# Two fused attention layers on eight cores: the seam between them, the output pieces and the first gate put in another order

## The chip, the cores and the metric

The kernel runs on the 8 cores of one Trainium2 chip. Four images are shared by eight cores: two cores take the same image, both compute all of the first layer and the sums of the second, and each writes its own half of the output tokens. The cores don't talk to each other. The time is that of the whole launch in microseconds (us), set by the slowest core. A core has five engines that run side by side and wait for each other only on semaphores: TensorE (PE, matmuls into PSUM), VectorE (DVE), ScalarE (ACT), GpSimd (POOL) and SyncE (SP), which here issues every DMA.

## What is computed

Each image has 256 channels of 64 x 64 = 4096 tokens. The reference, cut to what matters (`_gn` is a group norm over 32 groups of 8 channels):

```python
# layer 0: x = x + L0(_gn(x))
z = mean * cfc[None, :, 0] + std * cfc[None, :, 1]      # statistics of each channel
s = xf * jax.nn.sigmoid(z)[:, :, None]                   # the gate
theta, phi, g = projections of s to 128 channels, each with a bias
attn = softmax(einsum('nci,ncj->nij', theta, phi), axis=-1)    # 4096 x 4096
nl = einsum('oc,ncl->nol', out_w, einsum('ncj,nij->nci', g, attn)) + out_b
out = s + nl
# layer 1: x = x + L1(_gn(x)), linear attention with 8 heads
q = softmax(q, axis=2) * scale; k = softmax(k, axis=3); v = v / n
out = einsum('bhde,bhdn->bhen', einsum('bhdn,bhen->bhde', k, v), q)
y = einsum('bchw,oc->bohw', out, w_out) + b_out
return (y - mean(y)) * rsqrt(var(y) + EPS) * g           # over the channels
```

## The kernel before, in words

Tokens lie along the free dimension in chunks of 512; a channel's 256 values are two tiles of 128 partitions. Most products are done as three passes: both operands are split into a high part (an fp32r copy, made by ScalarE) and a low part (the rest, by GpSimd or VectorE), and high x high, low x high and high x low are added in PSUM. A plain f32 matmul, which the trace records as two instructions, does the same in one call.

**The first gate.** The eight chunks of x are loaded one by one; VectorE takes `bn_stats` of each, ScalarE and GpSimd split it. `gate()` is then a chain of eleven small steps of VectorE with a grouping matmul of TensorE and five calls of ScalarE in it; its end, `ab`, scales the weights (`w_h` by ScalarE, `w_l` by VectorE), and then the projections start. TensorE runs `keep_clock` matmuls meanwhile, whose output nobody reads.

**The attention of layer 0** is cut into 128 cells of 128 queries x 1024 keys, and every engine walks the same steps s = 0 to 142 in an order written out by hand with lags. Cell n: `scores(n)` on TensorE at step n; `evac(n)` (copy and row maximum) on VectorE at n; `exp(n)` on ScalarE at n+4; `flip(n)` (32x32 transposes) on VectorE at n+5; `send(n)`, four DMAs that finish the turn from `cells` to `pT`; `prob_high` (ScalarE makes `ph`, step m+12) and `prob_low` (what remains stays in `pT`; GpSimd, for the last 12 VectorE); `weigh_high(m)` and `weigh_low(m)` on TensorE at m+14 and m+15, 8 and 4 matmuls of 256 columns. `ph` has two buffers, so `prob_high(m)` waits for `weigh_high(m-2)` and `prob_low(m-2)`. The last row of cells (124 to 127) has two steps for each cell. Eight weighings make a unit of 256 queries: `weigh(u)` multiplies it by the inverse sums `rb`, which come over TensorE (`inverse(u)`) and ScalarE (`inverse_copy(u)`); two units make a block, for which `out_high`, `out_low`, `output`, `residual_part` (gated x plus biases), `residual` and `x1_stats` follow.

**The seam.** The last block is done in two halves (`out_high_half`, `out_low_half`, `output_half`, `residual_half`). The weights of layer 1 are loaded by SyncE behind cell 125 (`WEIGHTS_AT`), into buffers 0 and 1 of the ring of cells, and split at steps 139 and 141 (`SPLIT_AT`). The first two of the blocks that layer 1 reads back (`load_x1`) and the statistics of all chunks must be there before `norm_columns()`, the second gate; then `k_proj(0)` starts the second layer.

**The output pieces.** At the end of layer 1 the 2048 tokens of the core go through five pieces: `y_prod(i)` (12 matmuls, six for each half o = 0 and 1, which are two banks), `square(i)` on ScalarE, `squares(i)` on VectorE, `var(i)` on TensorE, `inverse_deviation(i)` on ScalarE, and `z_and_y(i)`, four passes of VectorE. `var(i-1)` stands between the two halves of `y_prod(i)`.

## Time and profile before

| | us |
|---|---|
| median of 3 runs | 575.12 (574.26 to 632.73) |
| the profiled execution | 574.52 |
| its span on the slowest core (5) | 572.8 |
| spans of the eight cores | 567.5 to 572.8 |
| TensorE busy / VectorE / ScalarE / GpSimd | 533.7 / 467.2 / 392.8 / 342.9 |

The span runs from a core's first instruction to its last; the profiled execution is 1.7 us longer. A busy time is the union of an engine's instructions, so the engine that is busiest is only where to look first: what a change is worth is read from the stage that it touches. In a timeline row the bracket gives the idle time before the instruction and what ended it. The trace's PEclk is the clock that TensorE was granted, as a share of 2.4 GHz.

### The profile page before, as it was taken

To read this page: it belongs to the slowest core of one execution; us is meant where nothing else is said; L and a number is where in the kernel's file an instruction comes from. 1 tells how busy PE (TensorE), PEld (TensorE's weight loads), DVE (VectorE), ACT (ScalarE), POOL (GpSimd) and SP (SyncE) were. 2 spreads that over 40 slices of the span, in tenths; PEclk is the share of its full clock that TensorE was granted. 3 is DMA by queue.
4 is the path that set the end of the run, shared out by engine and by line. 5 is a ranking of instruction groups with operands and counts; after the bars stand their busy time and mean duration, and the time that the engine had idled before them with its cause. 6 is when DMAs were issued, how large, how long until landed. Compare 5 with 4: busy or idle time off the path is not lost. (4 is left out here: it accounts for less than half of the span.)

```text
span 572.8 us, 9344 instructions; the slowest of 8 cores (567.5 to 572.8 us)
## 1 busy us (share of the span) xinstructions
PE 533.7 (93%) x3288; PEld 476.3 (83%) x3288; DVE 467.2 (82%) x737; ACT 392.8 (69%) x602; POOL 342.9 (60%) x193
## 2 busy tenths in 40 slices
PE   0799999999999999999999999999998899999883
PEld 0677888999999999989999998999998889887762
DVE  4655889989799889879879988988978689788556
ACT  4434688878868877887877887787886445444453
POOL 6440018788978978978888897898850223333000
PEclk9999999999999999999999999999999799999998
DMA  8300688898888879878978878887778705322103
GB/s 228 102 2 0 205 259 190 209 230 197 201 201 228 226 172 251 227 164 238 233 176 233 223 194 206 216 232 175 227 213 200 242 3 82 64 38 48 27 19 128
DMA packets 114479, 96.06 MB, mean 168 GB/s; under 512 B 38272, under 2 KB 105472, under 8 KB 114432
## 3 DMA queue, kind: packets, MB, share of 16 engines
q1 hardware_dynamic: 114432, 95.46, 65.2%
q8 instruction: 26, 0.43, 0.3%
q14 instruction: 21, 0.17, 0.1%
HBM read 16.26 MB, written 8.39 MB: 43 GB/s over the span
## 5 line engine op out<-in xcount | busy, mean ns | idle before, releaser
L409 POOL TENSOR_TENSOR pT<-pT,ph 128x1024 fp32r<-128x1024 f32 x92 | 221.1, 2411 | 87.4 <-ACT ph L670 87.2
L861 DVE TENSOR_SCALAR_CACHE_REDUCE cells<-psA 128x1024 f32<-128x1024 f32 x128 | 154.3, 1206 | 35.2 <-PE psA L428 30.5
L871 DVE STREAM_TRANSPOSE cells<-cells 128x1024 f32<-128x1024 f32 x128 | 158.3, 1237 | 3.5 <-ACT cells L617 3.5
L670 ACT ACTIVATE ph<-pT 128x1024 fp32r<-128x1024 f32 x104 | 110.3, 1060 | 59.6 <-PE psO L515 43.6
L617 ACT ACTIVATE cells<-cells,nm 128x1024 f32<-128x1024 f32 x128 | 145.8, 1139 | 3.5 <-DVE nm L866 3.4
L513 PE MATMUL psO<-ph,gT_h 128*128 128x256 f32 x512 | 129.9, 286 | 3.2 <-ACT ph L670 3.2
L515 PE MATMUL psO<-ph,gT_l 128*128 128x256 f32 x512 | 129.2, 285 | 0.0
L513 PEld LDWEIGHTS psO<-ph,gT_h 128*128 128x128 f32 x512 | 98.6, 193 | 8.0 <-ACT ph L670 3.4
L424 PE MATMUL psA<-phi_h,th 128*128 128x512 f32 x256 | 103.2, 403 | 1.5 <-DVE phi_l L828 0.9
L515 PEld LDWEIGHTS psO<-ph,gT_l 128*128 128x128 f32 x512 | 98.6, 192 | 4.5
L428 PE MATMUL psA<-phi_l,th 128*128 128x512 f32 x256 | 100.5, 393 | 0.0
L425 PE MATMUL psA<-phi_h,th 128*128 128x512 f32 x256 | 100.0, 391 | 0.0
L524 PE MATMUL psO<-pT,gT_h 128*128 128x256 f32 x512 | 84.4, 287 | 0.0
L524 PEld LDWEIGHTS psO<-pT,gT_h 128*128 128x128 f32 x512 | 71.5, 192 | 0.0
L405 POOL TENSOR_TENSOR pT<-pT,ph 128x512 fp32r<-128x512 f32 x48 | 61.0, 1301 | 6.7 <-ACT ph L667 5.9
L428 PEld LDWEIGHTS psA<-phi_l,th 128*128 128x128 f32 x256 | 48.0, 188 | 11.4
L424 PEld LDWEIGHTS psA<-phi_h,th 128*128 128x128 f32 x256 | 48.1, 188 | 9.5 <-DVE phi_l L828 1.9
L425 PEld LDWEIGHTS psA<-phi_h,th 128*128 128x128 f32 x256 | 48.6, 190 | 6.1
L667 ACT ACTIVATE ph<-pT 128x512 fp32r<-128x512 f32 x48 | 27.7, 625 | 10.8 <-PE psO L515 9.0
L1157 POOL TENSOR_TENSOR l_t_l<-l_tf,l_t_h 128x1024 fp32r<-128x1024 f32 x7 | 16.7, 2389 | 26.7 <-ACT l_t_h L1367 26.7
L1163 POOL TENSOR_TENSOR l_qs<-l_qs,l_rq 128x512 f32<-128x512 f32 x8 | 8.4, 1049 | 30.5 <-DVE l_rq L1589 30.5
L384 POOL TENSOR_TENSOR x_l<-cells,x_h 128x1024 fp32r<-128x1024 f32 x8 | 18.7, 2363 | 12.6 <-DVE w_l L822 8.1
(200 smaller groups left out, 778.2 us busy)
## 6 DMA issues: line engine op xcount, KB each, us to landing
pT<-cells SPq DMA_DIRECT2D x512, 128.0 KB, 2.7
cells<-in_x SPq DMA_DIRECT2D x8, 512.0 KB, 10.1
xr<-in_x SPq DMA_DIRECT2D x7, 512.0 KB, 5.2
l_kT<-l_ke SPq DMA_DIRECT2D x28, 128.0 KB, 3.1
th_d<-th_out SPq DMA_DIRECT2D x6, 512.0 KB, 3.9
th<-th_d SPq DMA_DIRECT2D x6, 512.0 KB, 5.1
x_d<-xr SPq DMA_DIRECT2D x6, 512.0 KB, 4.0
l_xs<-x_d SPq DMA_DIRECT2D x6, 512.0 KB, 8.8
```

What stands on the lines that cost most here:

```text
L405: ins = pool.tensor_tensor(p, p.bitcast(F32), high.bitcast(F32), ALU.subtract)
L409: ins = pool.tensor_tensor(p, p.bitcast(F32), high.bitcast(F32), ALU.subtract)
L424: pe.matmul(out, lh, rh, start=start, stop=False)
L425: pe.matmul(out, ll, rh, start=False, stop=False)
L428: return pe.matmul(out, lh, rl, start=False, stop=stop)
L513: pe.matmul(psO[:, u % 2, 0:UNIT], self.gT_h[:, kt, :], self.ph[:, m % 2, i, :], start=(kt == 0), stop=False)
L515: ins = pe.matmul(psO[:, u % 2, 0:UNIT], self.gT_l[:, kt, :], self.ph[:, m % 2, i, :], start=False, stop=False)
L524: ins = pe.matmul(psO[:, u % 2, 0:UNIT], self.gT_h[:, kt, :], self.turned(u, kt), start=False, stop=(kt == L // P - 1))
L617: act.activation(self.cell(n), self.cell(n), ACT.Exp, bias=self.nm[:, r:r + 1], accum_out=self.den[:, u % 2, t, c:c + 1]).then_inc(self.ex ...
L670: ins = act.activation(self.ph[:, m % 2, :, :].rearrange("p k (a q) -> p a k q", q=QB), self.turned(u, at).bitcast(F32), ACT.Copy)
L861: ts_(self.cell(n), self.score_tile(n), 1.0, None, ALU.mult, ALU.max, accum_out=self.mx[:, r % 2, c:c + 1]).then_inc(self.evaced, 1)
L871: dve.transpose(self.cell(n), self.cell(n)).then_inc(self.flipped, 1)
```

## The change

1. **First gate.** The last chunk of x is loaded in two DMAs and its statistics are taken by halves. The wait for the weights is no longer ahead of the gate but in its middle. ScalarE starts `w_h` when `ab[:, 0]` is done, two small VectorE instructions earlier than before. The 18 idling matmuls between the grouping matmul and the projections become 2, and then one for each of the steps 3 to 11, each waiting for its step.
2. **The drain of layer 0** (steps 128 to 142). `flip` of cells 124 to 127 comes one step earlier. `out_high(6)` moves from step 128 to 129, `residual_part(6)` from 130 to 134, the gated last chunk (`last_residual_part`) from 126 to 138. The idling matmuls fall from 6 x 4 to 3 x 1.
3. **The seam.** The weights of layer 1 are loaded behind the last cell; `output_half` is a plain f32 matmul of `rb` by a new copy of the weights, `wout_f`, loaded ahead of them, so the high and low halves of `rb` are not made. `output_half(0)` moves from step 141 to 139, `residual_half(0)` ahead of the last `weigh`, its statistics behind it. The idling matmuls behind `output_half(1)` fall from 14 to 12 and those ahead of `k_proj(0)` from 6 to 4.
4. **The output pieces.** `var(i-1)` moves behind `y_prod(i)` for i above 1; the turn of the last q (`q_turn(LAST, 1)`) moves behind `y_prod(1)`; on ScalarE `square(i)` comes ahead of `inverse_deviation(i-1)`, except that `inverse_deviation(0)` stays ahead of `square(1)`; VectorE's `z_and_y(0)` moves ahead of `squares(1)`.

The diff, cut to its core:

```diff
-    LAST_AFFINE_AT, LAST_SUMS_AT = 126, 136
-    WEIGHTS_AT = CELLS - 3
-    SPLIT_AT = (139, 141)
-    HALF_HIGH_AT, HALF_LOW_AT, HALF_OUT_AT = 136, 137, 141
+    LAST_AFFINE_AT, LAST_SUMS_AT = 138, 136
+    SPLIT_AT = (140, 141)
+    HALF_OUT_AT = 139
+    NL_LAST_AT, AFFINE_LAST_AT = 129, 134
-    IDLING, IDLING_STEPS = 4, 6
+    IDLING, IDLING_STEPS = 1, 3
...
+    def flips(self, s):
+        early = [n for n in self.behind(s, self.FLIP_LAG) if n < CELLS - ROW_CELLS]
+        return early + [n for n in self.behind(s, self.EXP_LAG) if n >= CELLS - ROW_CELLS]
+    def steps_of(self, first, last):
+        return [first + b * BLOCK for b in range(NCK - 2)] + [last]
...
+        for h in range(2):
+            at = slice(h * UNIT, (h + 1) * UNIT)
+            sp.dma_start(self.x_raw(NCK - 1)[:, :, at], x_v[:, :, tokens(NCK - 1)][:, :, at]).then_inc(self.x_halves[h], 16)
...
         sp.wait_ge(sh.scored, CELLS)
+        sp.dma_start(self.wout_f[:], wout[:, :]).then_inc(self.wout_loaded, 16)
+        for n in range(CELLS - self.RING, CELLS - self.RING + 2):
+            sp.wait_ge(*self.sent(n))
+        load_weights()
         sp.wait_ge(sh.x1_stored, 16 * self.KEPT)
...
         def output_half(h):
+            pe.wait_ge(self.weighed, UNITS - 1 + h)
             if h == 0:
+                pe.wait_ge(self.wout_loaded, 16)
                 pe.wait_ge(self.rb_ready, UNITS)
                 pe.wait_ge(self.res_done, KT * (NCK - 1))
+            for k in range(KT):
+                pe.matmul(psM[:, k, h * UNIT:(h + 1) * UNIT], self.wout_f[:, k * P:(k + 1) * P], self.rb[:, h, :],
+                          start=True, stop=True).then_inc(self.out_mm, 1)
...
+        keep_clock(pe, psM[:, 0, 0:P], sh.grp[:], sh.ident[:], 2)
+        for n in range(3, self.STEPS + 1):
+            pe.wait_ge(self.step, n)
+            keep_clock(pe, psM[:, 0, 0:P], sh.grp[:], sh.ident[:], 1)
         pe.wait_ge(self.w_loaded, 80)
-        keep_clock(pe, psM[:, 0, 0:P], sh.grp[:], sh.ident[:], 18)
...
-        act.wait_ge(self.ab_ready, 1)
+        act.wait_ge(self.step, self.STEPS)
+        act.wait_ge(self.w_loaded, 80)
...
-        residual_half(0)
+            if s == self.HALF_OUT_AT + 1:
+                residual_half(0)
         weigh(UNITS - 1)
-        out_low_half(1)
+        half_stats(0)
         residual_half(1)
+        half_stats(1)
...
-                if i > 0 and o == 1:
-                    var(i - 1)
+                if i == 1 and o == 1:
+                    var(0)
...
+            y_prod(i)
             if i == 1:
                 q_turn(self.LAST, 1)
-            y_prod(i)
+            if i > 1:
+                var(i - 1)
```

VectorE in the drain of layer 0. STREAM_TRANSPOSE is a flip, `pT<-pT,ph` a `prob_low`, `rb<-psO,rb` a `weigh`, `l_xs<-psM,xr` a `residual`. Before, from the subtraction m = 116 to the first residual:

```order
L900 TENSOR_TENSOR pT<-pT,ph 128x8x128 [waits ph_ready]
L871 STREAM_TRANSPOSE cells<-cells 128x1024 [waits exped]
L900 TENSOR_TENSOR pT<-pT,ph 128x8x128 [waits ph_ready] x2
L871 STREAM_TRANSPOSE cells<-cells 128x1024 [waits exped]
L900 TENSOR_TENSOR pT<-pT,ph 128x8x128 [waits ph_ready] x2
L871 STREAM_TRANSPOSE cells<-cells 128x1024 [waits exped]
L900 TENSOR_TENSOR pT<-pT,ph 128x8x128 [waits ph_ready] x2
L892 TENSOR_TENSOR rb<-psO,rb 128x256 [waits rb_ready,pv_done]
L871 STREAM_TRANSPOSE cells<-cells 128x1024 [waits exped]
L925 TENSOR_TENSOR l_xs<-psM,xr 128x512 [waits out_mm,xr_ready]
```

and now, from the flips of cells 123 and 124:

```order
L879 STREAM_TRANSPOSE cells<-cells 128x1024 [waits exped] x2
L908 TENSOR_TENSOR pT<-pT,ph 128x8x128 [waits ph_ready] x2
L879 STREAM_TRANSPOSE cells<-cells 128x1024 [waits exped]
L908 TENSOR_TENSOR pT<-pT,ph 128x8x128 [waits ph_ready] x2
L879 STREAM_TRANSPOSE cells<-cells 128x1024 [waits exped]
L908 TENSOR_TENSOR pT<-pT,ph 128x8x128 [waits ph_ready] x2
L879 STREAM_TRANSPOSE cells<-cells 128x1024 [waits exped]
L908 TENSOR_TENSOR pT<-pT,ph 128x8x128 [waits ph_ready]
L900 TENSOR_TENSOR rb<-psO,rb 128x256 [waits rb_ready,pv_done]
L930 TENSOR_TENSOR l_xs<-psM,xr 128x512 [waits out_mm,xr_ready]
```

The last flip in each, that of cell 127, stood behind seven subtractions and the weigh; now it stands behind six and ahead of the weigh.

SyncE's queue over the last cells: a send is four DMAs `pT<-cells`. Before:

```order
L312 DMA pT<-cells 128x1x256 [waits flipped]
L312 DMA pT<-cells 128x1x256 x3
L1118 DMA l_wf<-in_wqkv 128x2x768 [waits cell_sent1,cell_sent0]
L1119 DMA l_wo<-in_wo 128x2x256
L312 DMA pT<-cells 128x1x256 [waits flipped]
L312 DMA pT<-cells 128x1x256 x3
L312 DMA pT<-cells 128x1x256 [waits flipped]
L312 DMA pT<-cells 128x1x256 x3
L353 DMA l_xs<-x_d 128x2x512 [waits x1_stored,scored]
L353 DMA l_xs<-x_d 128x2x512 x5
```

and now:

```order
L328 DMA pT<-cells 128x1x256 [waits flipped]
L328 DMA pT<-cells 128x1x256 x3
L328 DMA pT<-cells 128x1x256 [waits flipped]
L328 DMA pT<-cells 128x1x256 x3
L368 DMA wout_f<-in_wout 128x256 [waits scored]
L1127 DMA l_wf<-in_wqkv 128x2x768 [waits cell_sent1,cell_sent0]
L1128 DMA l_wo<-in_wo 128x2x256
L365 DMA l_xs<-x_d 128x2x512 [waits x1_stored]
L365 DMA l_xs<-x_d 128x2x512 x5
```

The loads of `l_wf` and `l_wo` have moved from ahead of the sends of cells 126 and 127 to behind them, and behind the new load of `wout_f`.

TensorE in the third output piece (six matmuls in each half), with `var(1)` (`l_ps<-l_ssq,omean`). Before:

```order
L1287 MATMUL l_ps<-l_q_h,l_mT_h 128x512 x2
L1287 MATMUL l_ps<-l_q_l,l_mT_h 128x512 x2
L1287 MATMUL l_ps<-l_q_h,l_mT_l 128x512 x2
L1272 MATMUL l_ps<-l_ssq,omean 128x512 [waits l1_turn_copied,l1_ss_ready]
L1287 MATMUL l_ps<-l_q_h,l_mT_h 128x512 x2
L1287 MATMUL l_ps<-l_q_l,l_mT_h 128x512 x2
L1287 MATMUL l_ps<-l_q_h,l_mT_l 128x512 x2
```

and now:

```order
L1296 MATMUL l_ps<-l_q_h,l_mT_h 128x512 x2
L1296 MATMUL l_ps<-l_q_l,l_mT_h 128x512 x2
L1296 MATMUL l_ps<-l_q_h,l_mT_l 128x512 x2
L1296 MATMUL l_ps<-l_q_h,l_mT_h 128x512 x2
L1296 MATMUL l_ps<-l_q_l,l_mT_h 128x512 x2
L1296 MATMUL l_ps<-l_q_h,l_mT_l 128x512 x2
L1281 MATMUL l_ps<-l_ssq,omean 128x512 [waits l1_turn_copied,l1_ss_ready]
L1296 MATMUL l_ps<-l_q_h,l_mT_h 128x512 [waits l1_z_ready]
```

`var(1)` has moved from between the halves to behind them.

## Rows read from the trace of the kernel before

**Rows 1.** Timeline of the first gate, core 5: start, duration, instruction, idle before it

```profile
20.02 0.60 DVE L775 BATCH_NORM_AGGREGATE mv<-bst 128x2 f32<-128x48 f32 x2 [0.33 <-DMA wout_raw<-in_wout]
...
21.58 5.63 PE L72 MATMUL psM<-ident,grp 128*128 128x128 f32 x36
...
25.00 1.13 ACT L726 ACTIVATE w_h<-w_raw,ab 128x384 fp32r<-128x384 f32 x2 [0.77 <-DVE ab L813]
...
25.66 1.15 DVE L822 SCALAR_TENSOR_TENSOR w_l<-w_raw,ab,w_h 128x384 fp32r<-128x384 f32 x2 [0.49 <-ACT w_h L726]
...
26.97 0.48 PE L434 MATMUL psO<-x_h,w_h 128*128 128x512 f32 x1
```

**Rows 2.** Timeline of VectorE over the seam of the layers, core 5

```profile
424.57 2.69 DVE L900 TENSOR_TENSOR pT<-pT,ph 128x1024 fp32r<-128x1024 f32 x1 [2.31 <-ACT ph L670]
...
428.34 2.33 DVE L900 TENSOR_TENSOR pT<-pT,ph 128x1024 fp32r<-128x1024 f32 x2
...
439.92 1.24 DVE L871 STREAM_TRANSPOSE cells<-cells 128x1024 f32<-128x1024 f32 x1
...
441.08 0.65 DVE L925 TENSOR_TENSOR l_xs<-psM,xr 128x512 f32<-128x512 f32 x1
...
446.32 1.27 DVE L65 BATCH_NORM_STATS2 bst<-l_xs 128x6 f32<-128x512 f32 x2
...
456.04 0.41 DVE L892 TENSOR_TENSOR rb<-psO,rb 128x256 f32<-128x256 f32 x1
...
459.30 0.66 DVE L1496 BATCH_NORM_AGGREGATE mv<-bst 128x2 f32<-128x54 f32 x2
```

**Rows 3.** Timeline over the seam of ScalarE, GpSimd and SyncE's queue, core 5

```profile
418.34 1.51 ACT L696 ACTIVATE x_last<-x_last,ab 128x512 f32<-128x512 f32 x2
...
444.02 1.06 ACT L670 ACTIVATE ph<-pT 128x1024 fp32r<-128x1024 f32 x1 [4.32 <-DMA pT<-cells]
...
422.53 1.30 POOL L394 TENSOR_TENSOR nl_l<-rb,nl_h 128x512 fp32r<-128x512 f32 x1 [1.59 <-ACT nl_h L684]
...
434.44 0.50 SPq L1118 DMA_DIRECT2D l_wf<-in_wqkv  x1
...
436.56 6.67 SPq L312 DMA_DIRECT2D pT<-cells  x7
```

**Rows 4.** Timeline of TensorE over the seam, core 5

```profile
421.30 1.05 PE L72 MATMUL psA<-ident,grp 128*128 128x128 f32 x8
...
445.13 0.58 PE L513 MATMUL psO<-ph,gT_h 128*128 128x256 f32 x1 [3.19 <-ACT ph L670]
...
460.89 0.28 PE L1293 MATMUL l_ps<-me,grp 128*128 128x4 f32 x2
...
464.61 0.40 PE L1203 MATMUL l_ps<-l_t_l,l_wh 128*128 128x512 f32 x1
```

**Rows 5.** Windows of core 5 and core 7 (last columns clock, DMA), core 7's wait

```profile
436.05:441.80 5.75, 5.75 (x49) 5.66 (x47) 4.95 (x7) 2.55 (x4) 0.00 (x0) 1.00 0.87 226
...
445.00:451.00 6.00, 5.87 (x27) 5.87 (x28) 5.18 (x8) 3.59 (x6) 0.00 (x0) 0.50 0.69 189
...
PE psO L513 <- ACT ph L670: 2.1, 1, 2.1
...
443.60:447.10 3.50, 3.50 (x20) 3.50 (x19) 3.50 (x7) 1.87 (x3) 0.00 (x0) 0.51 0.95 286
```

**Rows 6.** Timeline of TensorE in the output pieces, core 5

```profile
552.88 1.13 PE L1272 MATMUL l_ps<-l_ssq,omean 128*128 128x512 f32 x2 [0.71 <-DVE l_ssq L1603]
```

**Rows 7.** Groups by line, VectorE from 545 us, then its last instruction

```profile
L1616 DVE SCALAR_TENSOR_TENSOR l_xs<-l_z,pr,l_xs 128x512 f32<-128x512 f32 (+1 forms) x10 | 6.0, 642 | 0.2
...
L1610 DVE SCALAR_TENSOR_TENSOR l_z<-l_ps,l_bc,l_rstd 128x512 f32<-128x512 f32 (+1 forms) x10 | 6.0, 637 | 0.0
...
L1603 DVE TENSOR_TENSOR l_ssq<-l_sqr 128x512 f32<-128x512 f32 (+1 forms) x5 | 2.9, 586 | 7.7 <-ACT l_sqr L1420 7.7
...
569.34 0.88 DVE L1616 SCALAR_TENSOR_TENSOR l_xs<-l_z,pr,l_xs 128x256 f32<-128x256 f32 x2
```

More of the change, by code:

```diff
@@ L140, in __init__ @@
         self.x_last = sb("x_last", [P, KT, CK])
-        sb("x_last_pad", [P, 2, CK])
+        self.wout_f = sb("wout_f", [P, C])
+        sb("wout_pad", [P, 2 * CK - C])
         self.wout_h = sb("wout_h", [P, C], F32R)
@@ L176, in __init__ @@
         self.psM = ctx.enter_context(nc.psum_tensor("psM", [P, 2, CK], F32))
-        self.x_piece = [sem(f"x_piece{c}") for c in range(NCK)]
+        self.x_piece = [sem(f"x_piece{c}") for c in range(NCK - 1)]
+        self.x_halves = [sem(f"x_halves{h}") for h in range(2)]
         self.w_loaded = sem("w_loaded")
@@ L334, in sync @@
             send(n)
-            if n == self.WEIGHTS_AT:
-                for w in range(CELLS - self.RING, CELLS - self.RING + 2):
-                    sp.wait_ge(*self.sent(w))
-                load_weights()
             if n == 12:
@@ L413, in pool @@
             prob_low(m)
-            b, at = divmod(m - (self.NL_AT - self.LEAD), BLOCK)
-            if at == 0 and 0 <= b < NCK - 1:
-                out_low(b)
+            if m + self.LEAD in self.steps_of(self.NL_AT, self.NL_LAST_AT):
+                out_low((m + self.LEAD - self.NL_AT) // BLOCK)
     def pe(self, pe):
@@ L553, in output_half @@
         def output_half(h):
[L554 removed]
+            pe.wait_ge(self.weighed, UNITS - 1 + h)
             if h == 0:
+                pe.wait_ge(self.wout_loaded, 16)
                 pe.wait_ge(self.rb_ready, UNITS)
                 pe.wait_ge(self.res_done, KT * (NCK - 1))
[L558 removed]
             for k in range(KT):
[L560 to L567 removed]
+                pe.matmul(psM[:, k, h * UNIT:(h + 1) * UNIT], self.wout_f[:, k * P:(k + 1) * P], self.rb[:, h, :],
+                          start=True, stop=True).then_inc(self.out_mm, 1)
         pe.wait_ge(sh.consts, N_CONSTS)
[L570 to L571 removed]
+        pe.wait_ge(self.x_halves[0], 16)
+        keep_clock(pe, psM[:, 0, 0:P], sh.grp[:], sh.ident[:], 7)
         pe.wait_ge(self.step, 2)
@@ L709, in act @@
         for c in range(NCK):
-            act.wait_ge(self.x_piece[c], 16)
+            if c < NCK - 1:
+                act.wait_ge(self.x_piece[c], 16)
+            else:
+                for half in self.x_halves:
+                    act.wait_ge(half, 16)
             act.activation(self.x_h[c], self.x_raw(c), ACT.Copy).then_inc(self.xh_ready, 1)
@@ L731, in act @@
         for s in range(CELLS + self.LEAD):
-            b, at = divmod(s - self.NL_AT, BLOCK)
-            if at == 0 and 0 <= b < NCK - 1:
-                out_high(b)
+            if s in self.steps_of(self.NL_AT, self.NL_LAST_AT):
+                out_high((s - self.NL_AT) // BLOCK)
             for what, c in self.between(s - 1):
@@ L929, in x1_stats @@
             sh.chunk_stats(dve, b, self.x1_tile(b, xs)).then_inc(sh.stats, 1)
-        for c in range(NCK):
+        for c in range(NCK - 1):
             dve.wait_ge(self.x_piece[c], 16)
             sh.chunk_stats(dve, c, self.x_raw(c)).then_inc(sh.stats, 1)
+        for h in range(2):
+            dve.wait_ge(self.x_halves[h], 16)
+            at = slice(h * UNIT, (h + 1) * UNIT)
+            ins = sh.chunk_stats(dve, NCK - 1 + h, self.x_raw(NCK - 1)[:, :, at])
+        ins.then_inc(sh.stats, 1)
         dve.wait_ge(sh.consts, N_CONSTS)
-        dve.wait_ge(self.w_loaded, 80)
         gate()
@@ L947, in dve @@
                 g_low(i)
-            for n in self.behind(s, self.FLIP_LAG):
+            for n in self.flips(s):
                 flip(n)
@@ L1470, in act @@
             if i == 1:
+                inverse_deviation(0)
+            square(i)
+            if i == 1:
                 q_high(self.LAST, 1)
-            if i > 0:
+            if i > 1:
                 inverse_deviation(i - 1)
-            square(i)
         inverse_deviation(len(self.PIECES) - 1)
@@ L1685, in dve @@
             if i == 1:
+                z_and_y(0)
+            squares(i)
+            if i == 1:
                 q_low(self.LAST, 1)
-            squares(i)
-            if i > 0:
+            if i > 1:
                 z_and_y(i - 1)
```

47 lines of the change are left out of this document (12 added, 35 removed).

## The prediction

> **What bounds the kernel now.** I read the page first: TensorE is busy 93% of the span, so for most of the run its work sets the pace, and the change leaves that part alone. Then I read the timelines of the places that it touches, and asked at each what the next engine waits for. All times are core 5's, the slowest.
>
> In the first gate the projections start at 26.97, when the idling matmuls end [rows 1], although ScalarE began `w_h` at 25.00. In the drain of layer 0 a step costs TensorE 12 matmuls, 1.44 us (48 in 5.75) [rows 5], and four idling ones 0.8 to 1.05 more [rows 4]. It runs into a wait of 3.19 us that ends at 445.13 [rows 4], because ScalarE's copy for m = 124 waits 4.32 us for the cells [rows 3]: the send of cell 126 was issued at 436.56, behind the weights at 434.44 [rows 3]. Behind the wait the clock is half (0.50, 1.2 GHz) until 451 [rows 5]. The last `weigh` starts at 456.04, the second gate at 459.30 [rows 2]; its grouping matmul comes at 460.89 and the third matmul of `k_proj(0)`, which needs VectorE's low half, at 464.61 [rows 4]. In the output pieces `var(i)` waits for VectorE with half of `y_prod(i+1)` queued behind it [rows 6], so ScalarE, VectorE and TensorE take turns, and VectorE idles 7.7 us [rows 7].
>
> **First gate: -1.6 us.** The last chunk's statistics are bound by VectorE, not by the load; two halves cost one more fixed part of some 0.1 us. The wait for the weights, 0.33 us [rows 1], goes; the two nearly cancel, to -0.1. The start of `w_h`, 25.00, comes two small instructions earlier, so at 24.65, and is 0.57 us per half (1.13 for two), so the first matmul can start at 25.26 if the idling ones are out of the way. 18 of them took 5.63 us, 0.31 each [rows 1]; the new ones are bound to their steps, so the last is issued with step 11 and is out 0.2 to 0.4 later, at 25.0. The third matmul waits for `w_l`, which starts at 25.30 and takes 0.57 per half [rows 1]: 25.9; the sixth comes at 26.5. Before it came at 26.97 plus five of 0.23 = 28.1. I take -1.6; the ends are -0.1 (TensorE still late) and -1.7. All engines wait for this, so it reaches the end.
>
> **Drain of layer 0.** I walk the steps with the rows' durations, from 418.34, where everything still stands as before. Starts in a row are 0.05 to 0.1 closer than durations.
> - ScalarE no longer has the gated last chunk (1.51) at 418.34 [rows 3], nor `out_high(6)` ahead of the exp of cell 124. That exp must wait for the row maximum at 420.6 and ends at 422.2; the copies for m = 115, 116, 117 end at 421.1, 423.2, 424.7. GpSimd can start its last subtraction at 421.15, not 423.8, and end at 423.55.
> - VectorE then flips cells 123 and 124 (1.24 each [rows 2]) until 423.4 and is from there the engine in demand. A subtraction takes 1.17 (2.33 for two), but 2.69 when GpSimd is at work [rows 2]. GpSimd's `out_low(6)`, 1.30 [rows 3], now falls among them. I charge it in full: m = 116 ends at 424.7, m = 117 at 427.1.
> - From there VectorE never rests: flip 125, m = 118, 119, flip 126 (ends 431.7), m = 120, 121, flip 127 (ends 435.1), m = 122, `weigh` 0.35, `residual` 0.6, m = 123, `residual` 0.6, m = 124 (ends 440.0), statistics 1.2, m = 125 (ends 442.4), m = 126, 127 (ends 444.95). TensorE needs 1.44 a step and keeps up.
> - Cell 127 was flipped from 439.92 [rows 2]; now it is done by 435.1. Its send, which needs 2.3 us of issue and some 2.9 of landing (the median of these DMAs before), is there at 440, when ScalarE wants it. No wait for cells is left, and the weights, issued at 438, lie behind.
>
> The trace shows what GpSimd's overlap costs once, the 2.69. The Trainium skill (SBUF — State Buffer, "SBUF: two separate sides") says that VectorE with two SBUF inputs and GpSimd take a shared port in turns, the later one blocked for the whole instruction. By that rule the full 1.2 us stands; if the row were something else, the drain would be 1.2 us shorter.
>
> **The seam.** What is late next is `output_half(0)`. It stands in TensorE's queue at step 139, ahead of four groups of matmuls, and waits for `rb`, which ScalarE copies in step 140, behind m = 127. That copy starts when m = 125 is subtracted and the gated last chunk (1.51, now here) is done, at 442.7; it ends at 443.75 and `rb` at 444.05. TensorE had nothing else from 441.35: an idle stretch of 2.7 us. Then come two plain matmuls of 256 columns (half of the 512 columns' 1.13 [rows 6] each with its drain: 0.85 together), 12 + 12 + 4 matmuls (3.35), and the last `weigh` starts at 448.5 instead of 456.04.
>
> Behind it: five idling matmuls end at 449.3, the second output half needs 0.45 and 0.85 for its two results, and the residuals and statistics end at 451.45; before, the split into high and low halves by ScalarE and VectorE lay there. The second gate starts 7.85 us earlier than 459.30. Its grouping matmul waited for idling ones that were too many; with two fewer it comes at 452.75, 8.1 earlier, and `k_proj`'s third matmul, which waits for VectorE, 8.3 earlier than 464.61. The weights, which took 6.8 us to land, would be there at 445, split by 447 and their low halves (4.25 us of GpSimd) by 451, ahead of 455. Full clock throughout: **-8.3 us**.
>
> But 2.7 us is long. On core 7 a wait of 2.1 us was followed by 3.5 us at the half clock (0.51) [rows 5], on core 5 3.19 us by 6; on core 4 1.2 us by none. I therefore expect the clock to fall once more; the work behind the stretch is on the path, and 3.4 us at half rate is 1.7 us lost (6 us would lose 3). **-6.6 us** is the seam's likeliest value.
>
> **The output pieces: -3.7 us.** `y_prod(1)` no longer waits for the last q, and each `y_prod` runs through. The same walk, from the first `squares` at 546.95: `z_and_y(0)` 549.0 to 550.75, `squares(1)` to 551.5, q's low half to 552.1, `squares(2)` (its square ends at 553.9) to 554.6, `z_and_y(1)` from 555.3, and from there VectorE is without a gap: 2.8, 0.7, 2.8, 0.4, 2.8, 1.75, to 566.55. Its last instruction ended at 569.34 + 0.88 = 570.22 [rows 7]. VectorE's work, 6.0 + 6.0 + 2.9 [rows 7], is the same; of its 7.7 us idle some 4 stay. Ends: -2.5, if the last two `var` are late, and -4.2.
>
> **The sum.** -1.6 - 6.6 - 3.7 = -11.9, against the profiled execution's 574.52: **562.6 us**. That execution lies 0.6 below the median of 575.12, so I read it as typical. Two per cent, about what a measurement of this kernel can tell from no change, is 11.5 us, or 563.0.
>
> **The rivals.**
> 1. *The clock holds.* TensorE's pauses in the drain are short and the stretch of 2.7 us may be cut by an earlier copy. Then -8.3 counts in full: 560.9; without GpSimd's overlap as well, 559.7.
> 2. *The drain is paced by more than VectorE's sum.* The two `ph` buffers tie four engines together, and each hand-over that I took as free costs. With 0.15 us on each of 14 steps and a half clock of 6 us, 2.1 + 1.3 are lost: 566. The same comes if the first gate gives nothing.
> 3. *The idling matmuls were needed.* 21 of them go from the drain. If the clock fell at its beginning and stayed, the 14 steps from 421.3 on would take 2.88 us each on TensorE, with the output, the inverses and the half output some 5 more: the last `weigh` would start at 467, 11 later than now, the rest of the seam 1 later, and the gate and the pieces give back 5.3: 581. It decides from a pause near 2 us [rows 5] early in the drain; the walk shows none above 0.9.
> 4. *The change doesn't do what it says*: the cells wait behind another DMA, and the wait at 445.13 stays. Then only idling matmuls and the split fall out, some 2.5 us in the seam: 566.7.
>
> The Trainium skill (TensorE: Matmul & The Clock Gate, "Why this matters for your kernels") warns of idle gaps between bursts of matmuls, behind which the clock is back at half. Cores 5 and 7 agree; it speaks for the forecast over rival 1, and at its strongest for rival 3.
>
> **Chances.** Forecast 0.42, rival 1 0.23, rival 2 0.22, rival 4 0.10, rival 3 0.03. The forecast's own spread is 561.5 to 564. Faster by over 2% takes rival 1 and two thirds of the forecast, 0.51; slower by over 2% would be above 586, which only half of rival 3's tail reaches, 0.01; the rest is 0.48. The range goes from the cheap end of rival 1, 559.5, to the dear end of rivals 2 and 4, 567.5.
>
> **What would show it.** In the profile of the changed kernel: the first projection about 1.6 us earlier and no idling matmuls ahead of it; the copy for m = 124 waiting for VectorE and not for a DMA; one TensorE wait of 2 to 3 us ahead of the first `wout_f` matmul, with a half clock behind it; the last `weigh` some 30 us behind the last row maximum instead of 35.4; `y_prod` pieces unbroken and VectorE gapless over the last 11 us. The forecast is wrong if that wait is short, if a wait for cells remains, or if the weights reach GpSimd late.

## The result, and the profile after

The changed kernel took 568.48 us (median of 566.10, 568.14, 568.82 and 570.41), the kernel before 574.69 in the same session; the ratio is 0.9897, 95% interval 0.9857 to 0.9937. Run once more beside later kernels, it came to 0.9908 (0.9874 to 0.9941). So it is faster by 1%, or 6 us, where the prediction said 562.6 and 559.5 to 567.5: the median lies 1.0 above the range. The profiled execution took 566.1 us. Some executions are one to ten per cent longer, with a lower clock on cores of one die or both; the ratios compare the others (but one such of `changed_again`, 574.3, and one of `before_pe_shift`, 580.7, stayed in), and `changed_again`, where five of nine were such, has no median below.

The stages, read on all eight cores (mean, and the range in brackets), show where the 6.5 us of the mean span come from:

```
stage (start to start)                        before              after
first aggregation -> first projection         6.35 (5.8 - 7.0)    5.52 (5.3 - 5.8)
first projection -> last row maximum          393.0               392.9
last row maximum -> last weigh ("the drain")  33.1 (31.5 - 35.5)  31.5 (29.7 - 32.9)
last weigh -> second aggregation              3.4                 3.1
second aggregation -> first square (ScalarE)  86.8                86.6
first square (ScalarE) -> end of the span     27.0                23.5
span                                          569.8               563.2
```

The output pieces gave what was forecast, the first gate half of it, the drain a fraction. The rows below are core 0's, the slowest, unless another is named.

First gate, the timeline (as in [rows 1]):

```profile
20.16 0.66 DVE L782 BATCH_NORM_AGGREGATE mv<-bst 128x2 f32<-128x54 f32 x2
21.78 0.43 PE L583 MATMUL psM<-me,grp 128*128 128x4 f32 x2
22.07 3.68 PE L72 MATMUL psM<-ident,grp 128*128 128x128 f32 x22
22.25 0.16 DVE L792 COPY gs<-psM 128x4 f32<-128x4 f32 x1 [0.78 <-PE psM L583]
25.22 1.12 ACT L738 ACTIVATE w_h<-w_raw,ab 128x384 fp32r<-128x384 f32 x2 [0.50 <-DVE ab L818]
25.98 0.47 PE L449 MATMUL psO<-x_h,w_h 128*128 128x512 f32 x1 [0.23 <-ACT w_h L738]
```

The first projection now starts 0.76 behind `w_h` (on core 0 of before 1.32). It does so on all eight cores; before it was 0.76 to 1.97. But `w_h` itself came hardly earlier. On core 0 it is 5.06 behind the aggregation (4.98 before), because the grouping matmul starts 1.62 behind it instead of 1.21, after seven idling ones, and VectorE waits 0.78 for it. On the other seven cores `w_h` is 4.57 to 4.77 behind, where before it was 4.97 to 5.00.

The drain on ScalarE, and the two pauses of TensorE on the same core:

```profile
426.79 1.14 ACT L630 ACTIVATE cells<-cells,nm 128x1024 f32<-128x1024 f32 x1
...
430.90 1.06 ACT L683 ACTIVATE ph<-pT 128x1024 fp32r<-128x1024 f32 x1 [2.88 <-DMA pT<-cells]
431.86 0.36 ACT L691 ACTIVATE rb<-psM 128x256 f32<-128x256 f32 x1
...
436.62 1.06 ACT L683 ACTIVATE ph<-pT 128x1024 fp32r<-128x1024 f32 x1 [2.32 <-PE psO L530]
```

```profile
432.33 0.47 PE L439 MATMUL psM<-nl_h,wout_h 128*128 128x512 f32 x1 [3.50 <-issue]
...
447.16 1.10 PE L576 MATMUL psM<-rb,wout_f 128*128 128x256 f32 x4 [2.29 <-ACT rb L691]
```

The copy for m = 120 waits 2.88 us for **cell 124**. The copy of `rb` for the inverse stands behind it in ScalarE's queue, and for that TensorE waits ahead of the output of chunk 6: 3.50 us. (The trace names no releaser there, but the kernel lets this output wait for `rb_ready`, and it starts 0.11 behind the end of the copy.) It is the wait of [rows 3], moved from m = 124 and cell 126 to m = 120 and cell 124. Every core has it: 1.7 to 2.9 us for the cell, 2.4 to 3.5 on TensorE. The clock in windows (us, busy time of PE, PEld, DVE, ACT and POOL, granted clock, DMA share, GB/s), core 0:

```profile
430.00:432.00 2.00, 0.00 (x0) 0.00 (x0) 0.29 (x2) 1.10 (x2) 0.00 (x0) 1.00 0.85 201
432.00:434.00 2.00, 1.67 (x5) 1.38 (x6) 2.00 (x2) 2.00 (x3) 0.00 (x0) 0.67 0.89 199
434.00:436.00 2.00, 2.00 (x10) 1.81 (x9) 1.59 (x2) 0.30 (x2) 0.00 (x0) 0.50 0.27 65
436.00:440.00 4.00, 3.79 (x31) 3.58 (x30) 2.16 (x3) 3.38 (x5) 0.00 (x0) 0.99 0.59 133
```

Core 3, whose clock held, two us behind its pause:

```profile
432.00:434.00 2.00, 2.00 (x19) 2.00 (x18) 1.42 (x3) 1.31 (x2) 0.00 (x0) 1.00 0.48 127
```

Behind its pause core 0 runs at 1.2 GHz for 3.4 us, with 10 matmuls in two us where core 3 has 19. This fell on cores 0, 1, 4, 6 and 7, with pauses of 2.9 to 3.5, and not on cores 3, 5 and 2, with 2.4, 2.7 and 3.2. The second pause, 2.3 on all eight, was followed by another fall on cores 4 and 6.

The seam and the output pieces, VectorE:

```profile
451.64 0.42 DVE L900 TENSOR_TENSOR rb<-psO,rb 128x256 f32<-128x256 f32 x1 [2.91 <-PE psO L539]
...
454.74 0.66 DVE L1509 BATCH_NORM_AGGREGATE mv<-bst 128x2 f32<-128x54 f32 x2
...
542.16 0.42 DVE L1616 TENSOR_TENSOR l_ssq<-l_sqr 128x256 f32<-128x256 f32 x1 [0.64 <-ACT l_sqr L1431]
...
549.26 0.69 DVE L1616 TENSOR_TENSOR l_ssq<-l_sqr 128x512 f32<-128x512 f32 x1 [1.92 <-ACT l_sqr L1431]
...
560.91 0.88 DVE L1629 SCALAR_TENSOR_TENSOR l_xs<-l_z,pr,l_xs 128x256 f32<-128x256 f32 x2
```

From the first `squares` to the end of the last y it is 19.6 us; before, [rows 7] with the first at 546.95, 23.3.

### The profile page after: what moved, and what is told of

The parts are those of the page before. It is cut to its first block and busy times, and to the rows that moved or that the text cites. A ratio compares the mean times of both kernels' runs of the same rounds, so it can differ in the third digit from the quotient of the medians.

```text
span 564.4 us, 9212 instructions; the slowest of 8 cores (561.1 to 564.4 us)
## 1 busy us (share of the span) xinstructions
PE 525.6 (93%) x3222; PEld 467.0 (83%) x3222; DVE 466.0 (83%) x737; ACT 391.3 (69%) x600; POOL 343.5 (61%) x193
## 5 line engine op out<-in xcount | busy, mean ns | idle before, releaser
L539 PE MATMUL psO<-pT,gT_h 128*128 128x256 f32 x512 | 83.2, 284 | 0.0
L1172 POOL TENSOR_TENSOR l_qs<-l_qs,l_rq 128x512 f32<-128x512 f32 x8 | 8.4, 1049 | 30.5 <-DVE l_rq L1602 30.5
```

The source lines that it names most:

```text
L539: ins = pe.matmul(psO[:, u % 2, 0:UNIT], self.gT_h[:, kt, :], self.turned(u, kt), start=False, stop=(kt == L // P - 1))
```

## The experiments

Kernels of a group ran together on one chip, beside the kernel before. "Drain" is the mean of the cores in the profiled execution, "falls" the cores with a half clock in it.

```
kernel                us      ratio (95% interval)      drain  range        falls
before                574.7                             33.1   31.5 - 35.5  5
changed               568.5   0.9897 (0.9857, 0.9937)   31.5   29.7 - 32.9  5
changed_again                 0.9908 (0.9874, 0.9941)   32.3   29.6 - 34.2  7
order_only            565.7   0.9841 (0.9823, 0.9859)   29.8   28.5 - 32.6  3
fetch_later           567.9   0.9863 (0.9832, 0.9893)   32.3   31.0 - 34.1  8
filled                566.8   0.9854 (0.9833, 0.9876)   30.5   29.4 - 32.1  0
all_three             564.9   0.9829 (0.9809, 0.9848)   29.7   29.0 - 30.2  0
code_shift            568.8   0.9887 (0.9858, 0.9917)   33.2   29.6 - 35.7  7
order_shift_fill      564.1   0.9813 (0.9796, 0.9830)   29.4   28.9 - 30.0  0
idling_back           567.1   0.9865 (0.9845, 0.9884)   32.5   31.7 - 33.4  4
tail_only             570.4   0.9926 (0.9909, 0.9943)   32.8   31.6 - 34.5  4
pe_shift              568.0   0.9886 (0.9867, 0.9905)   31.4   29.6 - 32.6  7
order_peshift_fill    564.2   0.9821 (0.9808, 0.9834)   29.3   28.9 - 29.8  0
gate_only             574.2   0.9994 (0.9985, 1.0002)   34.8   33.4 - 35.7  6
gate_pe_shift         573.7   1.0000 (0.9990, 1.0009)   34.2   32.1 - 36.1  7
before_pe_shift       574.7   1.0029 (1.0001, 1.0058)   34.3   32.5 - 35.7  6
order_peshift_fill2   563.1   0.9813 (0.9798, 0.9828)   29.2   28.9 - 29.6  0
order_peshift         563.6   0.9822 (0.9807, 0.9837)   29.6   28.8 - 30.7  3
```

A drain is read from one execution of each kernel. The changed kernel's two gave 31.5 and 32.3, so a difference of under 1 us between two drains says little by itself.

**Is it the cell, the clock or VectorE?** Core 0's SyncE in the changed kernel:

```profile
408.26 8.27 SPq L328 DMA_DIRECT2D pT<-cells  x11
416.58 0.60 SPq L345 DMA_DIRECT2D xr<-in_x  x1
417.22 15.88 SPq L328 DMA_DIRECT2D pT<-cells  x24
```

The transfers are issued without a break from 408 to 433 us, 0.66 apart (15.88 / 24), four to a cell. Cell 124 was transposed by 422.3, its four were issued from 425.1 to 427.6 and the last landed at 430.8. The Trainium skill (Perfetto Trace Analysis, "What 'DMA-bound' means") counts an issuing engine whose track is solid with transfers as a bound of its own, beside the DMA engines; these rows agree. Theory A is that the queue costs, B that only the clock fall does, C that VectorE paces the drain anyway.

order_only:

```
-        for n in range(CELLS):
+        for n in (*range(CELLS - 5), CELLS - 4, CELLS - 5, *range(CELLS - 3, CELLS)):
```

> The changed kernel with one difference: SyncE sends cell 124 ahead of cell 123 (both have been transposed by the time its queue is free; 124 is wanted first, by the copy for m = 120). Theory A (queue): in the drain all eight cores wait 1.7 to 2.9 us for cell 124 because SyncE issues its transfers back to back and is 2 to 2.8 us behind the transposition; this goes through to the end. Then ScalarE's wait for that cell falls under 0.5 us, TensorE's pause ahead of the output of chunk 6 from 2.4-3.5 to about 1 us, part of it (0.8 to 1.1) comes back as a wait for cell 125, and the stretch from the last row maximum to the last weigh falls from 29.7-32.9 (mean 31.5) to 29-31 (mean 30.0); device time about 1.5 under the changed kernel's. Theory B (clock): the wait itself is hidden and only the half clock behind it costs: no change on the cores without a fall (29.7 to 30.6 stay), 1.4 to 2.5 less on the others. Theory C (VectorE's sum and the hand-overs pace the drain): the stretch stays within 0.5 us of 31.5.

```profile
427.63 1.06 ACT L683 ACTIVATE ph<-pT 128x1024 fp32r<-128x1024 f32 x1
...
432.37 1.06 ACT L683 ACTIVATE ph<-pT 128x1024 fp32r<-128x1024 f32 x1 [1.33 <-DMA pT<-cells]
```

On core 5 the copy for m = 120 no longer waits, that for m = 122 waits 1.33 for cell 125. On the six cores where cell 124 was in time TensorE's first pause is 0.7, and none of them has a fall there. The time fell by 2.8 us. Theory A holds, with one correction: on cores 0 and 2 cell 124 was still late. And the path now leads through cell 125: on the four cores without a fall that had cell 124 in time, the waits for cell 125 are 1.2, 1.3, 1.5 and 2.4 us, and the drains 28.5, 28.6, 28.8 and 29.7, which is 27.3 plus that wait.

fetch_later (the fetch of chunk 6 was issued behind cell 120):

```
-    STORE_AT, FETCH_AT, FETCH_LAST_AT = 36, 40, 114
+    STORE_AT, FETCH_AT, FETCH_LAST_AT = 36, 40, 125
+    FETCH_SIX_AT = 124
...
+            if n == self.FETCH_SIX_AT:
+                fetch_x(self.KEPT)
```

> The changed kernel with one difference: the two fetches of x that stand in SyncE's queue behind cells 120 and 114 stand behind cells 124 and 125, so nothing but cells is ahead of cell 124. One issue is 0.60 to 0.65 us of the queue. Theory A: cell 124 lands 0.65 us earlier if only the nearer fetch counts, 1.3 if the queue never catches up; the wait falls from 1.7-2.9 to 0.5-2.2, the stretch from the last row maximum to the last weigh by 0.65 to 1.3, and by 1.4 more where a clock fall goes with it. Theory B: no change on cores without a fall. Theory C: no change.

Cell 124 was issued sooner behind the last row maximum (4.9 us instead of 5.8 on core 0), but the mean wait for it stayed at 2.3. The tile's view on core 5, its four issues alone:

```profile
L329 SPq DMA_DIRECT2D pT<-cells x4: 543/590/601, 423.5 to 425.4; - x4
...
DMA to landing us min/median/max: 2.6/2.7/4.1
```

The slowest transfer took 4.1 us (up to 5.1 on core 7). Part of it is what delays cell 124 in the changed kernel too (below), and the fetch now lies right behind the cell on the same DMA engines and ahead of cell 125. All eight cores had a fall. A miss: what the issue gave, the landing took back.

filled:

```
+            if s == self.OUT_AT + (NCK - 2) * BLOCK:
+                keep_clock(pe, psA[:, 1, 0:P], sh.grp[:], sh.ident[:], 8)
             if at == 0 and 0 <= b < NCK - 1:
                 output(b)
             if s == self.HALF_OUT_AT:
+                keep_clock(pe, psA[:, 1, 0:P], sh.grp[:], sh.ident[:], 7)
                 output_half(0)
```

> The changed kernel with 8 idling matmuls ahead of the output of chunk 6 and 7 ahead of the first output half, where TensorE waits 2.4 to 3.5 and 2.3 us on every core. They take about 0.26 us each, so they lie inside the waits but for 0.5 us at most. Theory A: the wait for cell 124 stays at 1.7 to 2.9, the clock holds at 2.4 GHz on all cores between 415 and 450, and the cores that had a fall (0, 1, 4, 6, 7) lose it and with it 1.4 us for one fall, 2.5 for two: the stretch from last row maximum to last weigh is 29.7 to 31 on all, mean 30.4; device time 1 to 2 us under the changed kernel's. Theory B: the same with every core at 29.7. If falls do not depend on these pauses, they stay and nothing is won, or up to 0.5 us lost.

No core has a fall, although the waits for cell 124 are as long, on core 4 longest of all:

```profile
431.43 1.06 ACT L686 ACTIVATE ph<-pT 128x1024 fp32r<-128x1024 f32 x1 [4.18 <-DMA pT<-cells]
```

This run gives the price list of the drain. With w the wait for cell 124, the drains are 30.8, 30.1, 30.6, 29.4, 32.1, 30.2, 30.5, 30.5 for w = 2.8, 2.1, 2.7, 1.5, 4.2, 2.3, 2.6, 2.5: **28.0 + w** within 0.2 on every core. The cores of the changed kernel without a fall lie on the same line (w = 2.6, 1.7, 2.1: 30.6, 29.7, 30.1); those with one fall are 1.3 to 1.5 above it, those with two 2.4 to 2.6. So theory A, with the fall on top; B and C are out. The line isn't shown for a wait near zero: there cell 125 takes over, as in order_only.

all_three:

> The changed kernel with the three edits of the other runs together: cell 124 sent ahead of 123, the two fetches of x behind cells 124 and 125, and idling matmuls in TensorE's two pauses. Theory A: no core waits over 0.3 us for cell 124 and under 0.5 for 125, no clock fall in the drain; the stretch from the last row maximum to the last weigh is 28.0 to 29.0 on all cores (28.0 is what the prediction's walk gave without a fall), 2.5 to 3.5 less than now; device time 564.5 to 566 where the changed kernel takes 568.5 (ratio to the kernel before 0.983). Theory B gives 29.7 on all cores and 566.5; theory C 31 and 568.

No falls, but 29.0 to 30.2 and not 28 to 29: cell 124 was in time on every core, and the copy for m = 122 waited 1.7 to 2.9 us, on seven cores for cell 125, which has the fetch ahead of it here (2.0 on core 5, where order_only had 1.3). The drains are 27.3 plus that wait within 0.3 on every core. The time, 564.9, is inside what A gave, the drain 1 us above it.

**What else makes cell 124 late?** In the changed kernel its last landing lies 3.4 to 4.1 us behind its last issue on every core, the neighbours' 2.6 to 3.0. Core 5, the four issues, and the DMA queues from 425 to 427.5:

```profile
L328 SPq DMA_DIRECT2D pT<-cells x4: 543/590/594, 422.7 to 424.5; - x4
...
DMA to landing us min/median/max: 2.6/2.8/4.1
```

```profile
q1 hardware_dynamic: 482, 0.44, 72.3%
q8 instruction: 1, 0.02, 3.5%
```

One packet of code, 16 KB, took one of the 16 engines for 3.5% of 16 x 2.5 us = 1.4 us. Such a packet comes every 20 us or so; here it fell on cell 124 on all eight cores (425.6 to 427.9 us). Whose code is it?

code_shift (SyncE), and later pe_shift (TensorE):

```
+        for _ in range(64):
+            sp.wait_ge(self.x_piece[0], 16)
```

```
+        for _ in range(96):
+            pe.wait_ge(sh.consts, N_CONSTS)
```

> The changed kernel with one difference: 64 more waits in SyncE's program ahead of the first cell, on a semaphore that is up long before, where SyncE idles anyway. They only shift the places at which its instructions are loaded. In the changed kernel a load of 16 KB takes one of the DMA engines for 0.9 to 1.4 us at 425.6 to 427.9 us, while cell 124 is in flight, and on all eight cores that cell lands 3.4 to 4.1 us behind its last issue, the others 2.6 to 3.0. If the load is the cause, it now falls 2 to 6 us earlier, on cell 121 or 122 (wanted late), cell 124 lands 2.6 to 2.9 behind its last issue, ScalarE's wait for it falls from 1.7-2.9 to 0.5-1.7 and the stretch from the last row maximum to the last weigh by the same 1.1 us and by the clock falls (1.4 each) that go with shorter pauses: mean 29.7 instead of 31.5. If cell 124 is slow for another reason (the first cell of a row, the load on the DMA engines), it stays at 3.4 to 4.1 and nothing changes.

The 64 waits moved only a small load (8 KB, queue q14, from 434 to 415 us); the large one stayed at 426.5 to 428.0 and cell 124 late. A miss, and the wrong owner. In its profiled execution SyncE's queue began cell 124 2.1 to 4.8 us behind the transposition, where the changed kernel had 1.8 to 2.9, which fits the longer drain of 33.2; why it was further behind isn't known, and the time is the changed kernel's.

> The changed kernel with one difference: 96 more waits in TensorE's program ahead of its first matmul, where it idles; the semaphore is up. 64 waits in SyncE's program moved only the small loads of code (8 KB, from 434 to 415 us), and cell 124 stayed slow; the loads of 16 KB came 1.4 us earlier in the kernel with more idling matmuls, so they are TensorE's. With 96 instructions more they come 5 to 8 us earlier, at 419 to 421 instead of 426 to 427, on cells 121 and 122, which are wanted late. If that load is what makes cell 124 late, its landing falls to 2.6 to 2.9 us behind its last issue and no issue of it takes over 0.7 us on any core; the wait for it falls from 1.7-2.9 to 0.6-1.7, the drain by 1.1 and by the falls that go with it: mean 29.5 to 30.3, device time 566.5. If cell 124 is slow for a reason of its own, nothing changes.

Here the large load came at 422.1 to 423.7, so it is TensorE's. The same view as above, core 1 (five issues in the window):

```profile
L328 SPq DMA_DIRECT2D pT<-cells x5: 544/592/598, 424.5 to 427.0; - x5
...
DMA to landing us min/median/max: 2.6/2.6/2.7
```

Cell 124 landed 2.6 to 2.8 behind its last issue on all eight cores, and the wait fell from 2.3 to 1.7 on the mean. Half of the expected 1.1: on seven cores the load now held the queue up for 0.5 to 1 us at cell 123 or 124, ahead of the last issue. And 7 cores still had falls behind pauses of 1.8 to 3.1. So the mechanism is shown, but alone it moves the time by nothing that the interval can tell (0.9886 against 0.9897 and 0.9908).

> The changed kernel itself, once more and in more rounds, beside the kernels that follow. Its first four times spread over 4.3 us (566.1 to 570.4) where the kernel before spreads over 1.3. If the spread comes from clock falls behind the pause ahead of the output of chunk 6 (1.4 us for one, 2.5 for two, on a changing set of cores), it comes again: 566 to 570.5, median 568.0 to 568.5, and in the profile drains of 28.0 us plus the wait for cell 124 on cores without a fall, and 1.4 more for each fall. If the first chip was odd, the times lie closer together, 566 to 567.

It came as expected: 566.5 to 569.2, 10 falls on 7 cores in the profiled one. The kernels without a fall in their profile spread over 0.5 to 2.0 us.

**The idling matmuls that were taken out.** idling_back sets `IDLING, IDLING_STEPS = 4, 6` again:

> The changed kernel with the idling matmuls of the first six steps of the drain as before: 4 in each instead of 1 in each of three. By the prediction's walk VectorE paces these steps and TensorE has slack, so most of the 21 matmuls (0.26 us each, 5.5 us) are hidden; they also run before the wait for cell 124 and shorten that pause. Theory A: the wait for cell 124 shrinks as the copy is wanted later, the pause of TensorE falls by 1 to 2 us and with it some clock falls; the stretch from the last row maximum to the last weigh is 30 to 32.5, mean 31.0 to 32. If the removal of the idling matmuls was what won, it is 33 or more, as before the change; if their removal was what cost (clock falls), it is 30.5 or less and without falls.

```profile
426.15 1.05 PE L72 MATMUL psA<-ident,grp 128*128 128x128 f32 x8
```

Core 2's TensorE has no pause until 445.6, and the drain is 31.7 on all four cores without a fall, whether cell 124 was in time (two of them) or waited for 0.8 and 1.2 us: with them TensorE sets the pace. Without them these cores would stand at 28.0 + 2.3 = 30.3. So taking them out gained 1.5 us, and the falls it let in cost 1.3 to 2.6 on most cores: the time is no better than with them (0.9865).

**The other parts alone.**

> The kernel before with the order of the output pieces alone changed (y_prod, squares, q's low half, z_and_y and the deviations as in the changed kernel). The prediction gave -3.7 us (-2.5 to -4.2) from the first squares to the end; in the changed kernel's trace that stretch is 3.5 us shorter on the mean of the cores. It stands at the end behind everything, so it must come out whole and alone: 571.0 to 571.4 where before is 574.7, ratio 0.994. If it only collects what other parts freed, under 1 us.

4.3 us (0.9926 of 575.0), and 3.7 in the mean of the stage: the pieces stand alone, a little above the forecast in time.

> The kernel before with the part of the first gate alone: the last chunk of x summed in two halves, no wait for the weights ahead of the statistics, the idling matmuls dealt out over the steps. The prediction gave -1.6 us (-0.1 to -1.7). In the changed kernel's trace the stretch from the first aggregation to the first projection is 0.83 us shorter on the mean of the cores and the aggregation itself comes no earlier. Everything waits for the first projection, so it must come out alone: 0.8 us, 574.2 where before is 575.0; 573.4 if the prediction's size holds.

The first projection came 0.8 us sooner behind the aggregation, the time is 0.3 lower by the ratio (-0.9 to +0.1). The drain was 1.7 longer, and 0.3 went in layer 1, from a cause that isn't known. The part takes six idling matmuls out of TensorE's program, and its large load came at 426.6 to 428.2 instead of 424.1 to 426.6. In the kernel before it had lain ahead of cell 124; now core 5's queue stood still in the middle of that cell:

```profile
L317 SPq DMA_DIRECT2D pT<-cells x4: 542/589/2302, 427.3 to 430.9; - x4
...
DMA to landing us min/median/max: 2.6/3.2/4.3
```

> The kernel before with the part of the first gate alone, and 96 waits more in TensorE's program ahead of its first matmul, where it idles. Without these waits the gate's part reached the first projection 0.8 us earlier, but the drain took 34.8 us instead of 33.1 (mean of the cores) and the end came only 0.5 earlier. There TensorE's 16 KB load of code came at 426.6 to 428.2 us, where before it came at 424.1 to 426.6, and fell on the issues of cell 124, which took 3.0 to 4.1 us instead of 2.5. If that is the cause, the load now comes at 421 to 424, cell 124 is issued in 2.5 us, the drain is back at 33.1 (32.5 to 33.5) and the kernel is 0.8 to 1.5 us under the kernel before: 573.3 to 573.9. If the drain is longer for another reason (the engines start it in another position), it stays at 34.8 and the time at 574.2.

> The kernel before with 96 waits more in TensorE's program ahead of its first matmul: the control. In the kernel before TensorE's load of code falls into a gap of SyncE's queue between cells 123 and 124, so moving it some us earlier takes nothing from cell 124; it can fall on cell 122 or 123, wanted late. The waits themselves lie in idle time. By the load theory the drain stays at 33.1 (32.6 to 33.6) and the time at 574.7, ratio 0.999 to 1.001. If the waits bring something of their own (a shift of other loads), it shows here.

Both missed: cell 124 was in time again on all cores, but the next large load, which had come at 439.1 to 442.9, now came at 437.7 to 440.8, into cell 126, which waits behind the weights in this order (4.3 us on core 5 before, 5.3 in gate_pe_shift). Both drains are 34.2 and 34.3. Against each other, with equal drains, the gate's part is worth about 1 us (573.7 and 574.7). Whether gate_only's whole 1.7 is the load isn't shown, since no position tried is free of it.

**A better version.** order_shift_fill sends 124 and 125 ahead of 123, with SyncE's 64 waits and the filled pauses; order_peshift_fill has TensorE's 96 waits instead, order_peshift no filling, order_peshift_fill2 two matmuls in the first pause and seven in the second.

> The changed kernel with cells 124 and 125 both sent ahead of 123, the 64 waits that shift SyncE's instruction loads, and the 8 and 7 idling matmuls in TensorE's two pauses. By the queue theory no cell is waited for over 0.4 us in the drain, no clock falls, and the stretch from the last row maximum to the last weigh is 27.5 to 28.5 on all cores (with the cell's wait w it was 28.0 + w on every core whose clock held); device time 1 to 2 under that of the three-edit kernel (564.9), 563.0 to 564.0. If something else comes up behind the cells (VectorE's sum, the weights), 29.0 to 29.7 and 565.

> The changed kernel with cells 124 and 125 sent ahead of 123, TensorE's loads of code shifted by 96 waits, and the 8 and 7 idling matmuls in TensorE's two pauses. The same with SyncE's shift took 564.1 us, with drains of 28.9 to 30.0 and waits of 0 to 2.0. If the 16 KB load is what is left of the waits, cells 124 and 125 land 2.6 to 2.9 behind their last issue, no wait is over 0.5 us, and the drain is 28.5 to 29.0 on all cores (28.9 was the one without any wait): 563.3 to 563.8. If it isn't, 564.1 again.

> The changed kernel with cells 124 and 125 ahead of 123, the 96 waits on TensorE, 2 idling matmuls ahead of the output of chunk 6 (not 8) and 7 ahead of the first output half. With 8 it took 564.2 us and drains of 28.9 to 29.8, although no cell was waited for over 1 us on six cores: 8 idling matmuls are 2.1 us, and with the cells in time TensorE has only about 0.7 us to idle there, so 1.0 to 1.4 us of them lie on the path. With 2 the drain is 27.6 to 28.5 where no cell is waited for, mean 28.4, and the time 563.0 to 563.6. If TensorE isn't on the path there, it stays at 29.3 and 564.2.

> The changed kernel with cells 124 and 125 ahead of 123 and the 96 waits on TensorE, without any idling matmuls added. The pause ahead of the output of chunk 6 is about 0.7 us, the one ahead of the first output half stays at 2.3 us. If the clock falls behind the second pause on some cores (2 of 8 in the run with the other order), these take 1.0 to 1.4 more in the drain, the others 27.6 to 28.5: the slowest core is 29.5, the time 563.5 to 564.5, with a spread of over 1 us. If nothing falls, it is the fastest of all: 563.0.

Measured 564.1, 564.2, 563.1 and 563.6. With filling, no fall; without, falls on cores 4, 6 and 7 behind the pause of 2.3 us. Two matmuls instead of eight shortened the drain by 0.1 at most (29.2 after 29.3), because a wait goes on to the next cell, here 126, on core 4:

```profile
436.45 2.01 ACT L687 ACTIVATE ph<-pT 128x1024 fp32r<-128x1024 f32 x2 [1.46 <-DMA pT<-cells]
```

No drain of any kernel is under 28.5. Only one core of the last four and of order_only and all_three had every cell in time, core 7 of order_shift_fill: there the eight idling matmuls hold the copy for m = 122 back for 1.6 us, and its drain is 28.9, again 27.3 plus that wait. With two or none of them a cell from 124 to 127 was late on every core, so what the drain would be with nothing in its way isn't shown. order_peshift_fill2 has the lowest time, 11 us under the kernel before and 5 under the changed one; by the ratio (0.9813) it is level with order_shift_fill.

## Why the prediction was wrong

**The step that failed is "No wait for cells is left".** Every core waited 1.7 to 2.9 us for cell 124 at the copy for m = 120. The prediction followed only cell 127 to its landing, and it charged that one 2.3 of issue and 2.9 of landing from the end of its transposition, as if SyncE's queue were empty. With the same two terms cell 124, transposed by 423.4, would have landed at 428.6, in time for the copy, which by the walk can't start before m = 118 is subtracted at 429.5. What the sum left out is the queue: a walk over four engines has no row for SyncE, whose issues began 1.8 to 2.9 us behind the transposition. On core 0 the copy could have started at 428.0 and the cell landed at 430.8, of which 2.8 are the backlog. A load of TensorE's code came on top, with a landing 3.4 to 4.1 us behind the last issue. Sending cell 124 ahead of 123 alone (order_only) ended the wait for it on six cores; moving the load alone (pe_shift) shortened it from 2.3 to 1.7.

**"TensorE needs 1.44 a step and keeps up", "the walk shows none above 0.9"**: it paused 2.4 to 3.5 us, behind `rb`'s copy, queued behind the late one. The walk without that wait gave 448.5 - 420.5 = 28.0 (its terms as written add up to 448.25), and the cores stood at 28.0 + w. That the two agree so closely is partly luck: the 28.0 of the cores is read off waits of 1.5 to 4.2 us, and no core shows it with w at zero.

**"I expect the clock to fall once more", 1.7 us**: right in kind, wrong in place. The pause ahead of `output_half(0)` was 2.3 (forecast 2.7) on all cores, with a fall behind it on two; the unforeseen pause brought five. One fall costs 1.3 to 1.5. The Trainium skill (TensorE: Matmul & The Clock Gate, "Why this matters for your kernels") warns of such gaps; here the same 2.3 us was followed by the half clock on two cores and not on six, and a pause of 3.2 on core 2 by none.

**The seam, -6.6.** I took it from core 5, whose drain was 35.5 where the mean of the cores was 33.1, so 2.4 us of the forecast were that core's bad luck in that execution. From the mean, drain, seam and layer 1 gave 2.2. Of the missing 4.4, 4.2 are accounted for: these 2.4, the wait (2.3) and the falls (1.2 on the mean), less the 1.7 that was allowed for a fall. Even the best execution, 566.1, lies 3.5 above the forecast; in the other three the slowest core is among those with the lowest granted clock (0.985 or 0.986), and the median lies 2.4 above that.

**The first gate, -1.6**: -0.83 on the mean, -1.5 against core 5's 7.0, again that core. The projection does wait for `w_h` alone, but 0.76 behind its start and not 0.61, and `w_h` came 0.2 earlier on seven cores and not at all on core 0, where 0.35 was forecast. That the two statistics and the wait for the weights nearly cancel was right: the aggregation started at 20.16 before and 20.15 now, on the mean.

**The output pieces, -3.7**: -3.5 in place, -3.7 alone by the stage, 4.3 by time.

**The overlap with GpSimd**, charged at 1.2: two subtractions took 3.47 with `out_low` (2.05, 1.30 before) beside them, 1.1 over 2.33. **The weights** were behind the cells and in time.

**The rivals.** Rival 1, the clock held, happened on three cores, above the wait. The rest is rival 4's mechanism in another place and rival 3's early pause in small (falls of 3.4 us, not one that stayed). By time rival 4 (566.7) is the nearest, and the median is 1.8 above it. Rival 2's remark that a first gate worth nothing gives 566 as well was a slip of its sum: 562.6 and 1.6 are 564.2. Rival 3's condition, "a pause near 2 us early in the drain", was met; its 581 was not, since the clock came back each time.

## What to carry to other kernels

When a step is brought forward, follow every transfer that it feeds to its landing, through the issuing queue with its backlog, and not only the last one. Forecast from the stages of all cores: the slowest core's rows hold its own bad luck, which the change doesn't remove. In the profiled executions pauses of TensorE of 1.7 us and more were followed by the half clock on some cores and not on others, and on none where idling matmuls were put into them, although 3.0 us of one pause stayed open (filled, core 4). So such a pause is worth closing or filling: 15 idling matmuls in two pauses were worth 1.7 us by the medians (the intervals of the ratios still touch) and half of the spread.

## What was not expected of the hardware

- Code is loaded by the engines that move the data: 16 KB for TensorE, every 20 us in the median (13 to 32), take one of 16 engines for 0.9 to 1.5 us (in a few cases 2 or more). A transfer that needs that engine landed up to 1.4 us late in the changed kernel, or it stops the issuing queue (one issue of 2.30 us instead of 0.59). Which transfer it meets depends on the number of instructions far ahead: 96 waits in idle time moved it by 4 us.
- One transfer costs SyncE 0.61 to 0.66 us with the one behind it; four are 2.4 to 2.6 of the 2.9 us that a cell takes, so its queue has little room to catch up.
- Equal pauses have unequal results: of eight cores with 2.3 us, two ran at 1.2 GHz behind it, for 3.4 us each.
